# Attention over eight images on one core: sums two steps behind the exponentials, rings of eight, maxima a chunk ahead, q and k two images ahead

## What was changed

The table of jobs gives way to two functions of the step's number, and all loops are unrolled. The weighted sums of a step are made two steps later than before, each with its own low part, and the rings hold eight buffers. A chunk's maxima are made one for each step (two for each step at some steps of the first image), and q and k of an image are made two images ahead, in steps 10 and 11. Four images of x are held instead of two. V is rounded straight from PSUM by ScalarE and its low part is subtracted from PSUM by VectorE, without the copy `v_full`; for the first image there is a copy, `v_first`. gamma is multiplied into V's weights, and the bias of V is added in the last operation, which removes `add_bias`. The rest of x moves from VectorE to GpSimd, and 11 low weights of 16 are on GpSimd instead of 8. The four scaling operations of a chunk become one.

```diff
-RING = 4
-POOL_STEPS = (1, 2, 3, 4, 5, 10, 11, 12)
 AHEAD = 2
+LAG = 2
+RING = 8
+IMAGES = 4
+DVE_LOW = (0, 4, 8, 13, 15)
+def max_jobs(s):
+    if s < 4:
+        return [(1, 2 * s), (1, 2 * s + 1)]
+    if s < 12:
+        return [(2, 2 * (s - 7)), (2, 2 * (s - 7) + 1)] if 7 <= s < 11 else []
+    chunk = (s + 12) // TILES
+    return [(chunk, (s + 12) % TILES)] if chunk < CHUNKS else []
+
+def side_jobs(s):
+    b, k = divmod(s, STEPS)
+    jobs = []
+    if b == 0 and k in (0, 1):
+        jobs.append(("qk", 1, k))
+    if k == 4:
+        jobs.append(("mt", 2 * b + 1, 0))
+    if k == 5 and b > 0:
+        jobs.append(("out", 2 * b - 1, 0))
+    if k in (6, 9) and b + 1 < BATCHES:
+        jobs.append(("v", b + 1, (6, 9).index(k)))
+    if k in (10, 11) and b + 2 < BATCHES:
+        jobs.append(("qk", b + 2, k - 10))
+    if k == 12 and b + 1 < BATCHES:
+        jobs.append(("mt", 2 * b + 2, 0))
+    if k == 13:
+        jobs.append(("out", 2 * b, 0))
+    return jobs
+
+def bank_of(job):
+    return PLACE[job] % 2
...
 # GpSimd
-                pool.tensor_scalar(x_bias[:, b.parity], x_sb[:, b.parity], gamma_bv[:, :], 1.0, ALU.add, ALU.mult)
+            def rest_of_x(n, h):
+                pool.tensor_tensor(x_lo[:, chunk(h)], image(n)[:, chunk(h)], x_hi[:, chunk(h)], ALU.subtract)
-                for it in range(CHUNK_TILES):
-                    last = pool.tensor_scalar(scaled[:, it], total[:, it, 0:CHANNELS], one_over[:, it:it + 1], gamma_col[:, :], ...)
+                pool.tensor_tensor(scaled[:, :], total[:, :, 0:CHANNELS], by, ALU.mult).then_inc(scaled_done, 1)
...
 # TensorE, sums of step s (all tiles but the last of a chunk)
                     for it in range(CHUNK_TILES):
                         hi(it)
-                    if k % 2 == 1:
-                        for i in (k - 1, k):
-                            wait_lo(i)
-                            for it in range(CHUNK_TILES):
-                                last = lo(i, it)
-                            last.then_inc(sums_step, 1)
+                    wait_low(pe, s)
+                    for it in range(CHUNK_TILES):
+                        last = lo(it)
+                    last.then_inc(sums_step, 1)
...
+            for s in range(ALL_STEPS + LAG):
+                if s + AHEAD < ALL_STEPS:
+                    score_tile(s + AHEAD)
+                if s < ALL_STEPS:
+                    for c, i in max_jobs(s):
+                        do_max(c, i)
+                if s >= LAG:
+                    weighted_sums(s - LAG)
+                if s < ALL_STEPS:
+                    for job in side_jobs(s):
+                        do_job(job)
...
 # ScalarE
+            def round_v(n, half, place):
+                act.activation(values[n % 2][:, quarter(half), CHANNELS:2 * CHANNELS], by_tiles(place), ACT.Copy)
+            for half in range(HALVES):
+                round_v(0, half, scores[:, half])
+                act.activation(v_first[:, half], by_tiles(scores[:, half]), ACT.Copy).then_inc(first_v_done, 1)
+            for h in range(HALVES):
+                round_x(1, h)
...
+            for s in range(ALL_STEPS):
+                b, k = divmod(s, STEPS)
+                if s + AHEAD < ALL_STEPS:
+                    exponentials(s + AHEAD)
+                for job in side_jobs(s):
+                    do_job(job)
+                if s >= LAG and (s - LAG) % TILES == TILES - 1:
+                    for half in range(2):
+                        take_low_sum((s - LAG) // TILES, half)
+                if k in (7, 8) and b + 2 < BATCHES:
+                    round_x(b + 2, k - 7)
...
 # VectorE
+            for s in range(ALL_STEPS):
+                b, k = divmod(s, STEPS)
+                if s > 0:
+                    for job in side_jobs(s - 1):
+                        do_job(job)
+                for c, i in max_jobs(s):
+                    do_max(c, i)
+                if s + 1 < ALL_STEPS and low_on_dve(s + 1):
+                    low_weights(s + 1)
+                if s >= LAG and (s - LAG) % TILES == TILES - 1:
+                    c = (s - LAG) // TILES
+                    for half in range(2):
+                        add_half(c, half)
+                    invert(c, 0, 1)
```

More of the change, by code:

```diff
@@ L29 @@
-from collections import namedtuple
 from contextlib import ExitStack
@@ L104, in bank_of @@
-def bank_of(job):
[L105 to L135, removed]
@@ L138, in lo_count @@
[L138 to L158, removed]
@@ L161, in wait @@
-def wait(engine, semaphore, count):
[L163 to L183, removed]
@@ new lines, with job_before, low_on_dve, low_count @@
+WORK_ORDER = [job for s in range(ALL_STEPS)
+              for job in [("mx", c, i) for c, i in max_jobs(s)] + side_jobs(s)]
+PLACE = {job: n for n, job in enumerate(WORK_ORDER)}
+def bank_of(job):
+    return PLACE[job] % 2
+def job_before(job):
+    n = PLACE[job] - 2
+    return WORK_ORDER[n] if n >= 0 else None
+def low_on_dve(s):
+    return s % STEPS in DVE_LOW
+def low_count(s):
+    return sum(low_on_dve(i) == low_on_dve(s) for i in range(s + 1))
+def max_count(chunk, i):
+    return MAXES * chunk + i + 1
@@ L191, in attention_program, with half_count, loads @@
+def half_count(n, h):
+    return HALVES * (n - 1) + h + 1
+def loads(n, each=1):
+    return 16 * each * ((n + 1) // 2 if n % 2 else n // 2)
+def wait(engine, semaphore, count):
+    if count > 0:
+        engine.wait_ge(semaphore, count)
 def attention_program(nc, x, Wq, bq, Wk, bk, Wv, bv, gamma, out):
@@ L264, in attention_program @@
         rest_loaded = sem("rest_loaded")
-        first_x_loaded = [sem(f"first_x_loaded{h}") for h in range(CHUNKS)]
-        x_loaded = [sem(f"x_loaded{p}") for p in range(2)]
+        first_x_loaded = [sem(f"first_x_loaded{h}") for h in range(HALVES)]
+        x_loaded = [sem(f"x_loaded{i}") for i in range(IMAGES)]
         spread_mx = [sem(f"spread_mx{p}") for p in range(2)]
@@ L327, in tiles_of_half, with tiles_slice, quarter, image @@
             return range(half * HALF_TILES, (half + 1) * HALF_TILES)
+        def tiles_slice(half):
+            return slice(half * HALF_TILES, (half + 1) * HALF_TILES)
         def half_columns(half):
             return slice(half * HALF_TILES * TILE, (half + 1) * HALF_TILES * TILE)
-        def wait_x(engine, b):
-            if not isinstance(index(b), int) or index(b) > 0:
-                engine.wait_ge(x_loaded[b.parity], loads(b))
+        def quarter(half):
+            return slice(half * CHUNK_TILES, (half + 1) * CHUNK_TILES)
+        def image(n):
+            return x_sb[:, n % IMAGES]
+        def by_tiles(place):
+            return place.rearrange("p (t c) -> p t c", c=CHANNELS)
+        def wait_x(engine, n):
+            if n > 0:
+                engine.wait_ge(x_loaded[n % IMAGES], 16 * (n // IMAGES + (n % IMAGES > 0)))
             else:
-                for h in range(CHUNKS):
+                for h in range(HALVES):
                     engine.wait_ge(first_x_loaded[h], 16)
+        def wait_low(engine, s):
+            engine.wait_ge(weight_lo_done if low_on_dve(s) else weight_lo_pool_done, low_count(s))
+        def wait_summed(engine, s):
+            if s >= 0 and s % TILES == TILES - 1:
+                engine.wait_ge(sums_done, 2 * (s + 1) // TILES)
+            elif s >= 0:
+                engine.wait_ge(sums_step, s + 1 - (s + 1) // TILES)
         @block.sync
         def _(sp):
[L342 to L357, removed]
+            def load_x(n):
+                sp.dma_start(image(n), x_dram[n]).then_inc(x_loaded[n % IMAGES], 16)
+            def spread(n):
+                p = n % 2
+                sp.wait_ge(qk_hi_done, half_count(n, HALVES - 1))
+                wait(sp, scores_done, STEPS * (n - 1))
                 sp.dma_start(k_hilo[p][0:HEAD, :].bitcast(fp32), qk_hi[HEAD:2 * HEAD, :].bitcast(fp32)).then_inc(spread_mx[p], 16)
@@ L364, in spread, with store_y @@
                 sp.dma_start(k_hione[p][0:HEAD, :].bitcast(fp32), qk_hi[HEAD:2 * HEAD, :].bitcast(fp32)).then_inc(spread_rest[p], 16)
[L366 to L383, removed]
+            def store_y(c):
+                sp.wait_ge(y_done, c + 1)
+                sp.dma_start(out_dram[c // HALVES][:, chunk(c % HALVES)], y_sb[:, c % HALVES]).then_inc(y_stored[c % HALVES], 16)
             sp.dma_start(w_qk[HEAD:2 * HEAD, :], Wk).then_inc(w_qk_loaded, 16)
@@ L393, in _ @@
             sp.dma_start(gamma_col[:, :], gamma.rearrange("(p a) -> p a", a=1).broadcast_to([128, 1])).then_inc(rest_loaded, 16)
[L394 to L402, removed]
+            for n in range(1, IMAGES):
+                load_x(n)
+            spread(1)
+            for b in range(BATCHES):
+                if b > 0:
+                    store_y(2 * b - 1)
+                    if b + IMAGES - 1 < BATCHES:
+                        load_x(b + IMAGES - 1)
+                if b + 2 < BATCHES:
+                    spread(b + 2)
+                store_y(2 * b)
+            for half in range(2):
```

(179 more changed lines are left out.)

430 lines of the change are left out of this document (144 added, 286 removed).

## The program it belongs to

```python
q = einsum('oc,bcn->bon', Wq, xf) + bq     # 64 rows
k = einsum('oc,bcn->bon', Wk, xf) + bk     # 64 rows
v = einsum('oc,bcn->bon', Wv, xf) + bv     # 128 rows
attn = softmax(einsum('bci,bcj->bij', q, k), axis=-1)     # 1024 x 1024 for each image
out = einsum('bcn,bmn->bcm', v, attn)
return gamma * out + x
```

## The kernel as it stood

| | before |
|---|---|
| median time | 269.19 us |
| the profiled execution's own time | 269.07 us |
| its span in the profile | 267.3 us |
| TensorE busy with matmuls | 238.1 us (89%) |
| VectorE busy | 193.0 us (72%) |
| ScalarE busy | 184.9 us (69%) |
| GpSimd busy | 180.9 us (68%) |
| mean granted TensorE clock | 0.99 |

### Profiler output for the unedited kernel

One profiled execution on the slowest core, in us unless ns is written; L12 is line 12 of the kernel. 1 busy time (PEld: TensorE's weight loads), 2 busy tenths in 40 slices (PEclk: granted clock), 3 DMA queues, 4 the chain that ended last, 5 costly groups with the idle time before them and its releaser, 6 DMA issues.

```text
span 267.3 us, 5580 instructions
## 1 busy us (share of the span) xinstructions
PE 238.1 (89%) x1734; PEld 202.8 (76%) x1734; DVE 193.0 (72%) x315; ACT 184.9 (69%) x357; POOL 180.9 (68%) x201
## 2 busy tenths in 40 slices
PE   7959889998899889798999988889899988979892
PEld 6538778877797778687798887777788777858781
DVE  1768758885779758795778857797587867697535
ACT  2656776968677775777678785868759686767760
POOL 8577438681899529865499809957199836967390
PEclk9997999999999999999999999999999999999998
DMA  3211180216503091032903064030920037010002
GB/s 98 79 34 47 28 208 2 74 47 147 131 2 119 13 228 38 2 118 56 218 0 115 3 164 112 0 118 0 216 58 31 8 86 189 0 40 0 21 22 78
DMA packets 8031, 19.72 MB, mean 74 GB/s; under 512 B 1744, under 2 KB 2256, under 8 KB 8016
## 3 DMA queue, kind: packets, MB, share of 16 engines
q1 hardware_dynamic: 7776, 19.50, 27.9%
q10 hardware_dynamic: 240, 0.03, 0.1%
HBM read 4.33 MB, written 4.19 MB: 32 GB/s over the span
## 4 chain that ended last, share of the span: by engine, by line
PE 48%; DMA 13%; ACT 11%; DVE 11%; issue 10%; SPq 4%; DVEq 1%; ACTq 0%; POOL 0%; POOLq 0%
DMA k_hilo<-qk_lo 13%; PE sums L603 12%; PE work L544 11%; PE sums L607 6%; PE scores L588 6%; PE scores L589 5%; ACT weight_hi L788 5%; DVE neg_max L860 4%; DVE weight_lo L900 3%; ACT weight L785 3%; PE work L537 2%; ACT qk_hi L745 2%; SPq L360 2%; SPq L359 2%; PE sums L653 2%
## 5 line engine op out<-in xcount | busy, mean ns | idle before, releaser
L785 ACT ACTIVATE weight<-scores 128x512 f32<-128x512 f32 x128 | 76.8, 600 | 49.6 <-PE scores L589 48.2
L465 POOL TENSOR_TENSOR weight_lo<-weight,weight_hi 128x512 bf16<-128x512 f32 x64 | 86.1, 1355 | 33.8 <-ACT weight_hi L788 30.8
L860 DVE TENSOR_REDUCE neg_max<-work 128x1 f32<-128x512 f32 x120 | 80.3, 687 | 19.5 <-PE work L544 19.0
L603 PE MATMUL sums<-values,weight_hi 128*128 128x258 f32 x512 | 88.3, 290 | 0.1
L603 PEld LDWEIGHTS sums<-values,weight_hi 128*128 128x128 f32 x512 | 79.1, 190 | 10.7 <-issue 0.6
L788 ACT ACTIVATE weight_hi<-scores 128x512 fp32r<-128x512 f32 x128 | 76.8, 600 | 0.0
L900 DVE TENSOR_TENSOR weight_lo<-weight,weight_hi 128x512 bf16<-128x512 f32 x64 | 54.4, 863 | 29.5 <-ACT weight_hi L788 29.2
L588 PE MATMUL scores<-q_hihi,k_hilo 128*128 128x512 f32 x128 | 53.4, 417 | 7.2 <-ACT q_lomax L763 6.4
L544 PE MATMUL work<-k_hilo,q_hihi 128*128 128x512 f32 x120 | 48.3, 428 | 9.1 <-DMA k_hilo<-qk_lo 5.4
L589 PE MATMUL scores<-q_lomax,k_hione 128*128 128x512 f32 x128 | 50.9, 397 | 0.0
L607 PE MATMUL sums<-values_b,weight_lo 128*128 128x130 bf16 x512 | 40.2, 221 | 3.9 <-DVE weight_lo L900 3.9
(11 more groups left out here) (73 smaller groups left out, 202.4 us busy)
## 6 DMA issues: line engine op xcount, KB each, us to landing
out<-y_sb SPq DMA_DIRECT2D x15, 256.0 KB, 2.4
x_sb<-in_x SPq DMA_DIRECT2D x7, 512.0 KB, 3.6
q_hihi<-qk_hi SPq DMA_DIRECT2D x14, 256.0 KB, 4.1
k_hilo<-qk_hi SPq DMA_DIRECT2D x7, 256.0 KB, 3.1
k_hilo<-qk_lo SPq DMA_DIRECT2D x7, 256.0 KB, 4.9
q_lomax<-qk_lo SPq DMA_DIRECT2D x7, 256.0 KB, 5.0
k_hione<-qk_hi SPq DMA_DIRECT2D x7, 256.0 KB, 4.9
x_sb<-in_x SPq DMA_DIRECT2D x2, 256.0 KB, 3.1
```

The source lines that it names most:

```text
L465: pool.tensor_tensor(weight_lo[:, r], weight[:, r], weight_hi[:, r], ALU.subtract).then_inc(weight_lo_pool_done, 1)
L603: return pe.matmul(sums[:, it, 0:VCOLS], weight_hi[:, r, tile(it)], values[p][:, j], start=(j == 0), stop=(j == TILES - 1 and it >= HALF_T ...
L785: act.activation(weight[:, r], scores[:, k % 2], ACT.Exp)
L860: dve.reduce_max(neg_max[:, h, t:t + 1], place, AX.X, negate=True).then_inc(neg_max_done, 1)
```

## On the chip

The kernel now needs 0.69% more time.

The changed kernel took 271.72 us, the median of 20 runs, beside 269.53 us of the kernel before (20 runs, taken with them): a ratio of 1.0069, 95% interval 1.004 to 1.0098. It is slower by 0.7%; 249.5 us were forecast. Only undisturbed runs are compared here, except that the profile of one experiment, the second half of q and k in step 14, is of a run 1.6% above that kernel's fastest; its granted clock in images 2 to 6 was 1.00.

A forecast was written before the change was run, and what follows sets the result against it. TensorE was taken to bound the kernel, with gaps. 269.2 us, less 20 from seven shorter images, plus 1.5 at the start, gave 250 us; the prediction was 249.5 us, range 243 to 261.

The forecast's parts named there:

- TensorE bounds the kernel: Whole kernel: TensorE was said to set the time, with gaps, an image taking about 31 us.
- the waits named in the profile before: TensorE's waits for the spread of q and k, maxima and low weights, which the change would serve earlier.
- GpSimd keeps pace: GpSimd in an image: 11 low weights of 1.36 us, 14.9 us, and some 6.5 us else, so it keeps pace.
- ScalarE is not the limit: ScalarE in an image: said to come close, about 26 us, of which 32 exponentials are 19.2 us.
- an image from 31.0 us to 28.1: Each image was to fall from 31.0 to about 28.1 us, seven images giving back 20 us.
- 3.5 us of an image for waits: TensorE's waits in an image: 3.5 us for q and k's spread, maxima, low weights and the two shared banks.
- 0.6 for places where ScalarE's side jobs fall on one step: ScalarE slower than TensorE where side jobs meet, as V and low sums in step 9: 0.6 us of an image left.
- The change leaves TensorE's work as it is: TensorE in an image: its work was to stay the same, and only what it waits for to move earlier.
- My pure work for an image: TensorE's products in an image at the pace of the chain, without waits: about 27.5 us.
- The start: 1.5 us: Start of the kernel: V copies, second image's x, doubled maxima and later sums were to cost about 1.5 us more.
- The strongest way to the other side: ScalarE's and VectorE's in-order queues on two alternating banks pass delays on: image 32 us, kernel 277 us; slower by over 1%, 0.07.

## Afterwards

### Why the prediction was wrong

**What was right.** TensorE bounds the kernel, and the waits named in the profile before (the spread of q and k by DMA, the maxima's rows, the low weights) did go: together 9.6 us in five images before, none after. GpSimd keeps pace: no wait of TensorE in images 2 to 6 names it. ScalarE is not the limit: over the whole span it was idle 34.9 us ahead of its exponentials, waiting for scores.

**The step that failed: an image from 31.0 us to 28.1.** I held 3.5 us of an image for waits that the change would remove, those for the two shared banks among them, and left 0.6 for places where ScalarE's side jobs fall on one step. An image came to 30.8 us. I had looked at step 9, where V and the low sums meet, but as a sum of busy times; what counted was their order. **The main cause of the measured outcome is that the new order of jobs made new waits that cost 2.0 us in each image, nearly all of the 2.3 us by which an image is shorter without them (31.05 to 28.74).** They are two. ScalarE takes its instructions in order, and in step 9 the low sum of a finished chunk stood behind V's rounding, which needs a projection that TensorE makes only after that chunk; so the next chunk's sums waited about 1 us for their PSUM banks. Turning these two round on ScalarE, and nothing else, took an image to 29.7 us and the kernel to 263.2 us, 2.7% below the kernel before. And V, both halves of q and k, and the maxima's row came one step after another and, as the two PSUM banks alternate, into the same bank, so that each waited until ScalarE and VectorE had read out the one before. With q and k's second half made three steps later alone, an image took 29.9 us and the kernel 266.5 us. With both, and V of the second image earlier in the first, an image took 28.7 us and the kernel 257.5 us, 4.8% below the kernel before. That is about 14 of the 22 us between the forecast of 249.5 us and the measured 271.7; the rest lies in TensorE's work and in the start. The direction that I forecast was in the change; the order of a few jobs hid it.

**"The change leaves TensorE's work as it is": the term was mis-sized.** The number of products is the same, but low sums are made four at a time in every step instead of eight in every second, and the first float32 product behind such a group costs 0.31 us instead of 0.23. A chunk has 9 such places instead of 4, 10 more in an image at 0.08 us: an estimate of 0.8 us. It is near to what the waits leave over: TensorE waited 1.2 us less in an image than before, and the image was 0.3 us shorter. Making the low sums in pairs again, with all else as changed, took an image from 30.8 to 30.3 us and the kernel to 267.9 us, ratio 0.994 where the change has 1.007. My pure work for an image left these places out. Its terms add up to 27.9 us, not to the 27.5 that I wrote, so the waits before came to 3.1 us and not to 3.5; with the 0.8 it is 28.7, which is what an image took once both waits were gone.

**The start: 1.5 us was mis-sized.** I gave the start 1.5 us more; the first image took 37.35 us instead of 30.05. Of these 7.3 us some 2.4 are work moved forward, by an estimate: four maxima and six products for q and k more, ten products at 0.24 us. The seventh image has the six less, the eighth the four, 1.4 and 0.9 us of the 2.1 and 2.3 that these two gave back. Two maxima waited for the read-out of V, 0.72 and 1.86 us, and behind the second wait the granted clock fell to 0.51 for 3.2 us. With V of the second image made in steps 5 and 6 of the first, where no maxima are, one wait of 0.72 was left, the clock did not fall there, and the first image took 34.2 us, 3.2 less. With only the low sum put ahead of V's rounding it took 34.2 us as well: the wait of 1.86 became 0.73, and the clock stayed at 1.00 there. So the long wait came from the same order on ScalarE: VectorE reads out the rest of V only after it has added up the finished chunk, which needs the low sum. The rest, about 1.7 us, was not isolated; in the trace two maxima wait 0.9 us each in steps 1 and 2 for q and k's read-out, because two maxima and a side job in one step are three users of two banks. The split is rough, since each first image is read from one execution, and the clock was low at other places too.

**The strongest way to the other side** named the right mechanism, in-order queues and jobs on two alternating banks that pass delays on. I gave it an image of 32 us, the kernel 277 and slower by over 1% a chance of 0.07. An image came to 30.8 us, and with the longer start the kernel ended 0.7% slower: within 1%, which I had given 0.05.

### What to carry to other kernels

When a schedule is rebuilt, don't only add up the work of each engine in a step: for every in-order queue, ask whether an instruction that frees a buffer stands behind one that needs a later product. Here one such pair cost 1.1 us in each image, more than any other wait in it. A side job that goes through several engines wants a place where the next user of its bank is several steps away; jobs in neighbouring steps on buffers that alternate can all meet in the same one. Interleaving more finely was not free for TensorE: each return from a group of low sums, products of 130 columns, to one of 512 columns cost 0.08 us.

### What the runs showed of the hardware

The granted clock fell in the middle of the changed kernel's first image. By stretch (columns as in the tables by stretch, the clock in the third from last): first the changed kernel, then, about the same products, the kernel with the low sum ahead of the side job.

```profile
43.50:45.50 2.00, 0.14 (x1) 0.00 (x0) 1.57 (x5) 1.62 (x5) 1.62 (x3) 1.00 0.02 4
45.50:46.50 1.00, 1.00 (x8) 0.91 (x9) 1.00 (x2) 0.00 (x0) 1.00 (x2) 1.00 0.00 0
46.50:49.70 3.20, 3.20 (x14) 2.62 (x11) 1.71 (x3) 1.34 (x3) 0.98 (x1) 0.51 0.02 5
```

```profile
46.50:49.70 3.20, 3.20 (x24) 2.78 (x24) 1.94 (x4) 1.67 (x3) 2.20 (x2) 1.00 0.02 5
```

After 2 us with 0.14 us of matmul and 1 us of full work at 1.00, TensorE ran 3.2 us at 0.51, that is at 1.2 GHz, and did 14 matmuls where 24 went through at 1.00 with a wait of 0.73 us ahead instead of 1.86. By an estimate from the two levels the fall cost 1.6 us, half of the 3.2, beside the wait itself. The Trainium skill, "TensorE: Matmul & The Clock Gate", Part 1, says that the clock has two levels, of which the lower is what an idle engine gets; the trace agrees on the levels, with 0.51 behind the wait and 1.00 in all of images 2 to 6, though here 1 us of work at full clock lay between the wait and the fall. Among the 20 runs of the changed kernel the three with a mean granted clock of 0.993 to 0.997 took 269.1 to 269.6 us, the others, at 0.977 to 0.991, 270.8 to 273.0.

VectorE's subtraction of two SBUF tensors takes 0.69 us (median of 40 in the changed kernel), and up to 1.66 where GpSimd is in one of its own. Of the changed kernel's third image (GpSimd and VectorE):

```profile
102.79 1.28 POOL L375 TENSOR_TENSOR weight_lo<-weight,weight_hi 128x512 bf16<-128x512 f32 x1 [0.35 <-ACT weight_hi L641]
102.97 1.65 DVE L741 TENSOR_TENSOR weight_lo<-weight,weight_hi 128x512 bf16<-128x512 f32 x1
104.03 1.73 POOL L356 TENSOR_TENSOR x_lo<-x_sb,x_hi 128x512 fp32r<-128x512 f32 x1
```

VectorE ended 0.55 us after GpSimd's first, and GpSimd's second, which takes 1.27 us elsewhere (106.96 us, the other half of the same image's), ended 1.14 us after VectorE: they went one after the other. The Trainium skill, "SBUF — State Buffer", section "Who interferes with whom", says that a VectorE instruction with two SBUF inputs contends with a GpSimd instruction that reads SBUF, through a port pair that it calls an exclusive lock; the trace agrees, with 1.65 us for the one and 1.73 for the other. No wait of TensorE in images 2 to 6 names these instructions.
